# Splitting the post-processing of the Q projection into three pieces between the next unit's matmuls

**Trace summary.** One profiled execution on the slowest core, in us unless ns is written; L12 is line 12 of the kernel. 1 busy time (PEld: TensorE's weight loads), 2 busy tenths in 40 slices (PEclk: granted clock), 3 DMA queues, 4 the chain that ended last, 5 costly groups with the idle time before them and its releaser, 6 DMA issues. The chain is left out here.

```text
span 4700.1 us, 38843 instructions; the slowest of 8 cores (4669.6 to 4700.1 us)
## 1 busy us (share of the span) xinstructions
PE 3619.2 (77%) x15274; PEld 1518.4 (32%) x15274; DVE 1118.7 (24%) x1179; ACT 903.6 (19%) x895; POOL 391.1 (8%) x343
## 2 busy tenths in 40 slices
PE   2576566666699999988999998993677777875974
PEld 1222222222244444433444443441122222321434
DVE  7132123333100000000000000004444454553006
ACT  2121022222100000000000000002334444442112
POOL 0000011111111111001111110000000000000000
PEclk9977777777799999999999999996788888987996
DMA  3301411111577775455887764543000000003448
GB/s 133 57 9 18 107 25 27 28 29 23 58 75 78 75 78 63 76 81 72 76 77 76 78 66 75 78 73 102 22 18 18 16 17 16 6 15 86 39 93 289
DMA packets 547235, 287.85 MB, mean 61 GB/s; under 512 B 457075, under 2 KB 528756, under 8 KB 540020
## 3 DMA queue, kind: packets, MB, share of 16 engines
q0 software_dynamic: 498480, 162.55, 32.5%
q1 hardware_dynamic: 48580, 122.82, 7.7%
HBM read 397.53 MB, written 50.33 MB: 95 GB/s over the span
## 5 line engine op out<-in xcount | busy, mean ns | idle before, releaser
L889 PE MATMUL p_dps<-p_hfm,p_dwb 128*128 128x512 bf16 x2816 | 626.5, 385 | 83.9 <-ACT p_gout L907 60.0
L817 PE MATMUL p_gps<-xn_fm,p_gwb 128*128 128x512 bf16 x2816 | 627.4, 381 | 40.3 <-DMA p_uwb<-wu 40.3
L824 PE MATMUL p_ups<-xn_fm,p_uwb 128*128 128x512 bf16 x2816 | 622.1, 379 | 0.0
L850 DVE SCALAR_TENSOR_TENSOR p_hfm<-p_ups,c_ups,p_sg 128x1024 bf16<-128x1024 f32 x88 | 113.0, 1284 | 1502.5 <-ACT p_sg L839 1502.5
L1279 ACT ACTIVATE p_ptb<-p_scr,st_bnegb 128x1024 bf16<-128x1024 f32 x320 | 366.5, 1148 | 531.7 <-DVE p_scr L1230 413.0
L1144 PE MATMUL p_sc<-p_qg,p_kfm 128*128 128x512 bf16 x640 | 290.8, 472 | 191.3 <-DVE p_ogs L1211 97.6
L889 PEld LDWEIGHTS p_dps<-p_hfm,p_dwb 128*128 128x128 bf16 x2816 | 277.8, 99 | 432.7 <-issue 114.6
L817 PEld LDWEIGHTS p_gps<-xn_fm,p_gwb 128*128 128x128 bf16 x2816 | 276.7, 98 | 377.4 <-issue 48.7
L824 PEld LDWEIGHTS p_ups<-xn_fm,p_uwb 128*128 128x128 bf16 x2816 | 275.6, 98 | 332.3
L693 PE MATMUL p_qps<-xn_fm,p_wbuf 128*128 128x512 bf16 x1024 | 278.3, 440 | 38.9 <-DMA p_wbuf<-wq 38.9
L839 ACT ACTIVATE p_sg<-p_gps,c_gates 128x1024 f32<-128x1024 f32 x88 | 98.1, 1115 | 1089.6 <-PE p_ups L824 1089.6
(11 more groups left out here) (138 smaller groups left out, 2482.0 us busy)
## 6 DMA issues: line engine op xcount, KB each, us to landing
p_gwb<-wg POOLq DMA_DIRECT2D x88, 512.0 KB, 6.4
p_uwb<-wu POOLq DMA_DIRECT2D x88, 512.0 KB, 8.4
p_dwb<-wd POOLq DMA_DIRECT2D x88, 512.0 KB, 5.6
p_xt<-x SPq DMA_DIRECT2D x32, 1024.0 KB, 7.1
y<-p_outb SPq DMA_DIRECT2D x16, 1024.0 KB, 10.1
p_wbuf<-wq POOLq DMA_DIRECT2D x16, 512.0 KB, 6.2
sp_q<-p_qout SPq DMA_DIRECT2D x64, 128.0 KB, 1.8
sp_g<-p_gout SPq DMA_DIRECT2D x32, 256.0 KB, 2.7
```

The lines of the kernel that those rows point to most:

```text
L817: tensor.matmul(gps[:, po + q4 * 512:po + (q4 + 1) * 512], gw_[:, ec * 128:(ec + 1) * 128], xn_cols(ec, hh * 1024 + q4 * 512, 512), start= ...
L824: mm = tensor.matmul(ups[:, po + q4 * 512:po + (q4 + 1) * 512], uw_[:, ec * 128:(ec + 1) * 128], xn_cols(ec, hh * 1024 + q4 * 512, 512), s ...
L850: vector.scalar_tensor_tensor(hfm[:, ic * 1024:(ic + 1) * 1024], ups[:, po:po + 1024], ups_c[:, ic:ic + 1], sg[:, po:po + 1024], ALU.mult, ...
L889: mm = tensor.matmul(dps[:, oc4 * 1024 + q4 * 512: oc4 * 1024 + (q4 + 1) * 512], wv_[:, oc4 * 128:(oc4 + 1) * 128], hfm[:, ic * 1024 + q4 ...
```

**Timings so far.**

| | us |
|---|---|
| runs | 4876.83, 4904.18, 4702.22 (median 4876.83) |
| profiled execution | 4701.66 |
| its span, slowest core (3) | 4700.1 |
| spans of all cores | 4669.6 to 4700.1 |
| mean granted TensorE clock, cores | 0.880 to 0.886 |
| stage p2, first to last projection matmul | 579.3 to 1174.5 |

**Reference program.**

```python
q = (x @ Wq.T).reshape(B, S, H, D).transpose(0, 2, 1, 3)   # H = 16, D = 128
q = _rms_norm(q, q_norm_w)        # x * rsqrt(mean(x*x) + EPS) * w
q, k = _rope(q, k)                # q * cos + _rotate_half(q) * sin
...
xn = _layernorm(x, axis=-1)
s = _L0_attn_ref(xn, ...)
g = _silu(_L0_ffn_ref(xn, ...))
x = x + s * g
```

**Change tried.** The post-processing `_post` becomes three functions. The sums of unit u - 1 (`_s1`) are issued ahead of the projection of unit u, the broadcast (`_s2`) after 16 of its 32 matmuls, the rotation (`_s3`) after 24. The last unit's three pieces follow at the end. No other engine's code is changed.

```diff
--- before.py
+++ after.py
@@ -641,12 +641,11 @@
                                     ALU.add).then_inc(cF.h, 1)
                                 cF.inc()
 
-                        def _post(tensor, v):
+                        def _s1(tensor, v):
                             po = (v % 2) * 1024
                             tensor.wait_ge(cQ.h, v + 1)
                             if v >= 1:
                                 tensor.wait_ge(cR.h, v)
-                            if v >= 1:
                                 tensor.wait_ge(cNX.h, 2 * v)
                             for q4 in range(2):
                                 tensor.matmul(
@@ -660,6 +659,8 @@
                                     start=True, stop=True)
                             mm.then_inc(cS.h, 1)
                             cS.inc()
+
+                        def _s2(tensor, v):
                             tensor.wait_ge(cR.h, v + 1)
                             if v >= 1:
                                 tensor.wait_ge(cF1.h, v)
@@ -670,6 +671,9 @@
                                     start=True, stop=True)
                             mm.then_inc(cB.h, 1)
                             cB.inc()
+
+                        def _s3(tensor, v):
+                            po = (v % 2) * 1024
                             tensor.wait_ge(cH.h, v + 1)
                             tensor.wait_ge(cE.h, v + 1)
                             for q4 in range(2):
@@ -683,6 +687,8 @@
                         @block.tensor
                         def _(tensor):
                             for u, (h, hh) in enumerate(qunits):
+                                if u >= 1:
+                                    _s1(tensor, u - 1)
                                 tensor.wait_ge(cWp[h % 2].h, 16 * (h // 2 + 1))
                                 if u >= 2:
                                     tensor.wait_ge(cH.h, u - 1)
@@ -695,11 +701,15 @@
                                             wv_[:, ec * 128:(ec + 1) * 128],
                                             xn_cols(ec, hh * 1024 + q4 * 512, 512),
                                             start=(ec == 0), stop=(ec == NEC - 1))
+                                    if ec == 7 and u >= 1:
+                                        _s2(tensor, u - 1)
+                                    if ec == 11 and u >= 1:
+                                        _s3(tensor, u - 1)
                                 mm.then_inc(cM.h, 1)
                                 cM.inc()
-                                if u >= 1:
-                                    _post(tensor, u - 1)
-                            _post(tensor, NU - 1)
+                            _s1(tensor, NU - 1)
+                            _s2(tensor, NU - 1)
+                            _s3(tensor, NU - 1)
 
                         @block.vector
                         def _(vector):
```

**Effect.** The edit saved 2.2% of the run time.

| | before | after |
|---|---|---|
| median of 10 runs, us | 4705.55 | 4597.35 |
| mean of the undisturbed runs among them, us | 4700.2 (6 runs) | 4598.6 (8 runs) |
| span of the profiled core, us | 4700.1 | 4595.8 |
| mean granted clock, cores | 0.880 to 0.886 | 0.901 to 0.904 |
| first projection matmul of the Q stage to first matmul of the feed-forward stage, us | 643.1 | 540.9 |

The ratio to the kernel before is 0.9784, 95% interval 0.977 to 0.9798: 2.2% faster, or 101.6 us by the means. In some executions the cores of a die ran at a lower clock and took longer; every ratio here is taken without these disturbed runs, and as the two filler runs in the old order and the control had only their profiled execution undisturbed, for these three one time is given and no ratio, and the readings rest on their traces.

What follows compares the result with a forecast made beforehand. It took a loop of handovers to bound the Q stage, no engine being full: the unit falls from 19.30 to 16.5 us (15.7 plus 0.8), 2.8 us less, 87 us for 31 units, so 4702 becomes 4615 us, range 4565 to 4670.

Steps and rivals of the forecast that it cites:

- which wait would end last: Q stage, TensorE: sums need the previous unit's maxima, ending 6.18 us after the rotation starts, later than 8 matmuls and one square.
- 15.7 us for the new unit: Q stage loop with a fast clock: sums to broadcast 4.09, broadcast to rotation 5.24, rotation to maxima 6.18, handover about 0.2.
- 0.8 us for slow matmuls: Q projection: part of the first 16 matmuls still run at 0.43 us after an idle stretch, making the unit 16.5 us.
- 5.24 us from broadcast to rotation: Second stretch of the new Q stage loop, one term of the 15.7 us unit.
- 6.38 us from the rotation to the next sums: Third stretch of the new Q stage loop: rotation to maxima 6.18 us and about 0.2 for the handover.
- The way to the other side: Q stage: three waits keep the granted clock low, unit 20.8 us, kernel about 4750 us; chance of slower 0.03.

Runs made afterwards that it cites:

- the two filler runs in the old order: Kernel before plus useless matmuls in both idle stretches: 14 and 10 of 64 rows, 4643.53 us; 14 and 9 of 128 rows with maxima early, 4634.15 us.
- the control: Kernel before with only VectorE's row product and two row maxima moved ahead of its multiply, TensorE's order unchanged: 4698.73 us against 4704.2 us.

**Why the prediction was right, and what it mis-sized.**

**The outcome and its cause.** The kernel became 2.2% faster (ratio 0.9784, by the means 101.6 us; the medians are 4705.55 and 4597.35 us). It was forecast at 4615 us, within 4565 to 4670, with 42% for faster by over 2% and 55% for a change within 2%: the time fell into the range, and the side of the 2% line that it fell on was held the less likely one. All of the gain is in the Q stage, where a unit of one head and half of the tokens went from 19.25 to 16.01 us on average, 31 times, 100.5 us. The change took TensorE's idle stretches away by putting projection matmuls into them, and this acts in two ways.

First, the chain itself is shorter. At a granted clock of 1.00 a unit of the new order took 14.78 us and a unit of the old order 16.18 us, so 1.4 us a unit or 43 us in all. Second, TensorE's clock is less often low: the granted clock of the stage rose from 0.76 to between 0.91 and 0.93. The old order lost 19.25 - 16.18 = 3.07 us a unit by the low clock, the new one loses 16.01 - 14.78 = 1.23 us, so 1.84 us a unit or 57 us.

The 16.18 us were measured with matmuls of no use put into both idle stretches of the old order and not one handover hidden. In six of the 31 units of that run the granted clock was 1.00; four of these took 16.18 or 16.19 us, two 16.34 and 16.46. On average the clock of the stage was 0.92 and the unit 17.04 us, and the kernel took 4643.53 us against 4703.48 us. In a second run, in which these matmuls filled the whole array in both stretches and the maxima stood ahead of VectorE's multiply, it was 4634.15 us against 4704.2 us, with a clock of 0.90. So a higher clock alone, with no handover hidden, took 60 and 70 us off.

**Right: which wait would end last.** The prediction said that the sums, put right behind their projection, would wait for the row maxima of the unit before. They did, 31 times and 111.5 us in all, 3.59 us each; in the kernel before, only the sums of the last unit had waited for them (5.32 us, once). With VectorE's maxima moved ahead of its multiply, the changed kernel took 4502.14 us (ratio 0.9598, 0.9552 to 0.9644) and the unit 12.73 us. The same edit in the kernel before left its unit at 19.28 us and took 4698.73 us. So it is the change that made this wait, and it holds back nearly as much as the change gained (95 us against 102).

**One piece alone is not enough.** The prediction priced the three pieces only together. With the sums alone moved ahead of the projection the kernel took 4739.07 us, slower than before (ratio 1.0074). The first idle stretch of 3.49 us was hidden, and 5.32 us of waiting for the maxima came in. From rotation to the next sums it took 6.04 us there and 5.91 us in the change; but in the change 8 projection matmuls stand in this stretch, and with the sums alone moved none. Broadcast or rotation were not moved by themselves.

**Mis-sized: the clock's share of the sum.** The prediction took 15.7 us for the new unit "with a fast clock" and added 0.8 us for slow matmuls. The terms of the 15.7 were read from units of the old order: 5.24 us from broadcast to rotation held a broadcast of 2.44 us, partly slow, and the 6.38 us from the rotation to the next sums held a slow rotation. At full clock they measure 4.78 and 5.91 us, and the unit 14.78, so the forecast was 0.9 us too long here. The addition for the slow part was too small: slow units measure 16.46 us, 1.7 more, and come two in three, so that the average lies 1.2 us above 14.78 and not 0.8. The two errors partly cancelled, 16.5 forecast against 16.01 measured, 2.8 us saved against 3.24, and 87 us against 100.5; that the total came so near owes something to luck. What failed is the account beneath: it priced the change as hiding of waits and asked of the clock only what it would cost the new order, not what the old order was already losing by it. A rival by which the clock alone makes most of the gain was not named, and the clock's share is the larger part, 57 us against 43.

**The way to the other side did not happen.** The prediction feared that three waits would keep the clock low throughout, for 20.8 us a unit. With all three pieces moved the clock rose instead. With only the sums moved the clock did stay at 0.75, and the unit took 20.57 us, but this likeness is chance: it is made of 9.76 us from sums to broadcast and 5.32 us of waiting for the maxima, not of the pieces that the prediction added.

The Trainium skill, in TensorE: Matmul & The Clock Gate, Part 1, says that "the default state is throttled, and activity releases the throttle". The traces agree in direction: the granted clock was 0.76 where TensorE waited 3.49 and 2.80 us in each unit, and 0.90 with these filled. They also show a limit to it: in that run TensorE was busy 488.44 of 500 us, and there still was a slow stretch in every unit.

**What to carry to other kernels.**

Where TensorE idles in short pieces and its granted clock is well below 1, price both: what the hidden wait takes off the chain, and what each order loses by slow matmuls. To tell them apart, fill the idle stretches with matmuls of no use, look for single turns of the loop without a slow matmul, and compare the two orders in such turns.

When a piece of a loop is issued earlier, list every semaphore it waits for and work out anew when each is given. Side work such as a row maximum that ended in time before (2.7 to 3.8 us ahead of the sums in three units of the kernel before) can become the wait that bounds the loop, and moving it on its own engine can then bring nearly as much again (95 us here, 102 by the change).

**What the runs showed of the hardware.**

- Work of no use made the kernel faster: 12 matmuls more in each unit, 4559.88 us instead of 4597.35 us, because the granted clock of the stage rose to 1.00 and 16 projection matmuls took 3.63 us instead of 5.31.
- A busy TensorE is not always a fast one. In the old order with both idle stretches filled by matmuls of 128 rows, the nine fillers right behind the broadcast (a product of one row of f32) took 0.43 us each in every unit and the 32 projection matmuls after them 0.21 each (6.79 us of weight loads for 32), with hardly any idle time between (TensorE busy 488.44 of 500 us). With ten fillers of 64 rows in their place six of 31 units had a clock of 1.00 (ten fillers in 2.35 us), most others had the slow stretch (4.03 us). The changed order with fillers has the same broadcast, but between runs of projection matmuls, and the 16 before it took 3.63 us. Why the slow stretch stood behind the broadcast in one and not in the other was not settled.
- The slow stretches keep step with the loop. In the changed kernel the units came in the pattern 14.78, 16.46, 16.46 us over most of the stage; in the kernel before, all but two of the first 30 took 19.2 to 19.3 us, though the slow matmuls fell now in the projection (9.22 us), now in the broadcast (3.55 us).
- Moving work on another engine can change TensorE's clock. With three VectorE operations of each unit moved, and nothing on TensorE, TensorE's wait for its sums fell from 3.59 to 1.54 us a unit, and the clock of the changed kernel's stage went from between 0.91 and 0.93 to 1.00.
